# A two-layer graph kernel: own orders for its first and last four pairs, and shared banks

**Profiler page.** One profiled execution on the slowest core, in us unless ns is written; L12 is line 12 of the kernel. 1 busy time (PEld: TensorE's weight loads), 2 busy tenths in 40 slices (PEclk: granted clock), 3 DMA queues, 4 the chain that ended last, 5 costly groups with the idle time before them and its releaser, 6 DMA issues.

```text
span 656.3 us, 14737 instructions
## 1 busy us (share of the span) xinstructions
PE 638.7 (97%) x4272; PEld 590.3 (90%) x4272; DVE 554.9 (85%) x2190; ACT 509.6 (78%) x1220; POOL 214.5 (33%) x476
## 2 busy tenths in 40 slices
PE   7799999999999999999999999999999999999995
PEld 7589999999999999999999999999999999999874
DVE  3678888888888888888888888888888888888874
ACT  3587888888888878788888888887878888888762
POOL 3442333233233233233323323323323322332340
PEclk8999999999999999999999999999999999999998
DMA  6212322321222222222232232223122223222101
GB/s 184 65 49 82 96 73 74 96 80 64 96 84 70 86 96 64 80 96 71 73 96 80 64 96 82 68 90 95 64 81 96 67 77 96 79 65 81 37 29 49
DMA packets 54442, 52.03 MB, mean 79 GB/s; under 512 B 3731, under 2 KB 54422, under 8 KB 54422
## 3 DMA queue, kind: packets, MB, share of 16 engines
q1 hardware_dynamic: 54422, 51.79, 25.0%
HBM read 35.00 MB, written 16.78 MB: 79 GB/s over the span
## 4 chain that ended last, share of the span: by engine, by line
PE 93%; ACT 2%; DVE 1%; POOL 1%; SPq 1%; DMA 1%; issue 1%; POOLq 0%; DVEq 0%; ACTq 0%
PE DD L586 17%; PE DD L596 14%; PE A L586 14%; PE CC L586 9%; PE DD L591 9%; PE T L601 8%; PE A L591 7%; PE CC L591 5%; PE A L702 4%; PE A L721 2%; PE T L662 2%; PE CC L731 1%; PE T L609 1%; DMA bk_f<-w_bk_dram 1%; POOL rstd L309 1%
## 5 line engine op out<-in xcount | busy, mean ns | idle before, releaser
L289 POOL TENSOR_TENSOR vareps<-mv,eps_c 128x4 f32<-128x4 f32 x68 | 13.6, 200 | 318.7 <-DVE mv L501 318.7
L586 PE MATMUL DD<-w_hi,h_hi 128*128 128x512 f32 x256 | 106.8, 417 | 0.0
L325 POOL TENSOR_TENSOR p_lo<-p2s,p_hi 128x512 fp32r<-128x512 f32 x64 | 76.6, 1197 | 77.6 <-DVE alpha L545 77.6
L586 PE MATMUL DD<-w_lo,h_hi 128*128 128x512 f32 x256 | 100.9, 394 | 0.0
L586 PE MATMUL A<-w_hi,h_hi 128*128 128x384 f32 x256 | 92.7, 362 | 0.0
L371 ACT ACTIVATE qkvs<-A 128x768 f32<-128x768 f32 x64 | 52.1, 813 | 45.5 <-PE A L591 45.5
L586 PE MATMUL A<-w_lo,h_hi 128*128 128x384 f32 x256 | 86.9, 340 | 0.0
L591 PE MATMUL DD<-w_hi,h_lo 128*128 128x512 f32 x256 | 80.7, 396 | 0.0
L601 PE MATMUL T<-ident,xn 128*128 128x128 f32 x512 | 76.9, 273 | 1.2 <-ACT xn L398 1.0
L398 ACT ACTIVATE xn<-x1s,nmr,rstd 128x256 f32<-128x256 f32 x128 | 71.6, 627 | 3.3 <-POOL nmr L318 3.3
L601 PEld LDWEIGHTS T<-ident,xn 128*128 128x128 f32 x512 | 61.5, 141 | 11.6 <-issue 2.7
(11 more groups left out here) (98 smaller groups left out, 1840.7 us busy)
## 6 DMA issues: line engine op xcount, KB each, us to landing
xs<-x_dram SPq DMA_DIRECT2D x64, 256.0 KB, 2.6
adjs<-adj_dram SPq DMA_DIRECT2D x64, 256.0 KB, 2.6
out_dram<-x1s SPq DMA_DIRECT2D x64, 256.0 KB, 2.2
w_f<-w_wk_dram SPq DMA_DIRECT2D x3, 256.0 KB, 5.3
w_f<-wv_t_dram SPq DMA_DIRECT2D x1, 256.0 KB, 4.3
wvt_f<-w1v_t_dram SPq DMA_DIRECT2D x1, 256.0 KB
w_f<-wqk_t_dram SPq DMA_DIRECT2D x1, 128.0 KB, 2.6
aw_f<-w_aw_dram SPq DMA_DIRECT2D x1, 2.0 KB
```

What stands on the lines that cost most here:

```text
L325: pool.tensor_tensor(out=p2_lo[:, :, :], in0=p2s[:, :, 0:D], in1=p2_hi[:, :, :].bitcast(F32), op=ALU.subtract).then_inc(p2_lo_ready, 1)
L586: nc.tensor.matmul(out_, h_hi[:, c, g], w[:, c], start=(c == 0 and n == 0), stop=False)
```

**Starting point.**

| what | before |
|---|---|
| time, median of 3 runs | 658.17 us (657.68 to 658.86) |
| time of the profiled execution | 658.15 us |
| its span | 656.3 us |
| TensorE matmuls busy | 638.7 us (97%), 4272 instructions |
| VectorE busy | 554.9 us (85%) |
| ScalarE busy | 509.6 us (78%) |
| GpSimd busy | 214.5 us (33%) |
| DMA | 52.03 MB, mean 79 GB/s |
| chain that ended last | TensorE 93% of the span |

**Task.**

```python
h = relu(layernorm(x))
q, k = split(h @ W_qk.T); v = h @ W_v.T            # 64, 64 and 256 wide
w = softmax(sum((q @ k.T) / 8 * adj, axis=-1), axis=nodes)
x = x + w * v
h = relu(layernorm(x))
Xw = h @ Wv + bv; sj = Xw @ aw[:d]; si = Xw @ aw[d:]
alpha = adj * exp(leaky_relu(sj[None, :] + si[:, None] + ab, 0.2))
T = alpha / (sum(alpha, axis=-1) + 1e-12)
H = h @ Wk[0] + bk[0] + (T @ h) @ Wk[1] + bk[1] + (T @ (T @ h)) @ Wk[2] + bk[2]
x = x + relu(H)
```

**Change tried.** The loop's step keeps its order on every engine. In front of it and behind it stand lists of their own for each engine (`fill` for the first four pairs, with the step in which pair 4's norm belongs; `drain` for the last four). In the fill, layer 0 of pairs 0 and 2 uses bank DD instead of A, and in the drain the pairs 61 and 63 use bank A for layer 1 instead of DD. h0 and h1 get two buffers, qkv four instead of two. The fold of the attention weights goes to bank CC and behind the first pair's scores. The score column is 2 wide instead of 128. The loads at the start have a new order. The core of the diff, with the lists of the fill, and of the drain that of TensorE:

```diff
-def over_steps(eng, pairs, step):
-    last = pairs + 4
+    def landed(self):
+        return self.base * (16 // RING) + 16 * (self.j // RING + 1)
+    def normed(self, layer):
+        if layer == 1:
+            return 5 if self.number(0) else self.base + (self.j + 6)
+        return self.base + (self.j + (1 if self.number(0, 1, 2, 3) else 2))
+def over_pairs(eng, pairs, fill, step, drain):
     lo, hi = 2 * RING, (pairs - 3) // RING * RING
-    for s in range(FIRST, lo):
-        step(Step(s // RING * RING, s % RING, pairs, True))
+    fill([Pair(0, s, pairs, True) for s in range(RING + 4)])
+    for s in range(RING, lo):
+        step(Pair(s // RING * RING, s % RING, pairs, True))
     with eng.Fori(lo // RING, hi // RING) as turn:
         for j in range(RING):
-            step(Step(turn * RING, j, pairs, False))
-    for s in range(hi, last):
-        step(Step(s // RING * RING, s % RING, pairs, True))
+            step(Pair(turn * RING, j, pairs, False))
+    for s in range(hi, pairs):
+        step(Pair(hi, s - hi, pairs, True))
+    drain([Pair(hi, s - hi, pairs, True) for s in range(pairs - RING, pairs)])
...
-        qkvs = sb("qkvs", [P, 2, G, QKV])
+        qkvs = sb("qkvs", [P, RING, G, QKV])
...
-        h0_hi, h0_lo = sb("h0_hi", [P, C, G, N], F32R), sb("h0_lo", [P, C, G, N], F32R)
-        h1_hi, h1_lo = sb("h1_hi", [P, C, G, N], F32R), sb("h1_lo", [P, C, G, N], F32R)
+        h0_hi, h0_lo = sb("h0_hi", [P, 2, C, G, N], F32R), sb("h0_lo", [P, 2, C, G, N], F32R)
+        h1_hi, h1_lo = sb("h1_hi", [P, 2, C, G, N], F32R), sb("h1_lo", [P, 2, C, G, N], F32R)
...
-        wcol = sb("wcol", [P, P])
+        wcol = sb("wcol", [P, G])
...
+        def layer0_bank(p):
+            return DD if p.number(0, 2) else A
+        def layer1_bank(p):
+            return A if p.number(PAIRS - 3, PAIRS - 1) else DD
+        def sj_row(p, g):
+            return A[:, g, 0:N] if p.exists(3) else T0t[:, g]
...
+            def fill(p):
+                wk_v = w1_wk.rearrange("k (c p) e -> k p c e", p=P)
+                load_x(p[0])
+                sp.dma_start(w0_f[:, :, 0:E2], wqk_t.rearrange("(c p) e -> p c e", p=P)).then_inc(w0_in, 16)
+                sp.dma_start(w0_f[:, :, E2:QKV], wv_t.rearrange("(c p) e -> p c e", p=P)).then_inc(w0_in, 16)
+                load_x(p[1])
+                load_adj(p[0])
+                load_x(p[2])
+                load_adj(p[1])
+                load_x(p[3])
+                sp.dma_start(wvt_f[:, :, :], w1v_t.rearrange("(c p) e -> p c e", p=P)).then_inc(fold_in, 16)
+                sp.dma_start(aw_f[:, :, :], w1_aw.rearrange("(c p) t -> p c t", p=P)).then_inc(fold_in, 16)
+                sp.dma_start(bv_f[:, :], w1_bv[:, :]).then_inc(fold_in, 16)
+                sp.dma_start(ab_f[:, :], w1_ab.rearrange("(a o) -> a o", a=1).broadcast_to([P, 1])
+                             ).then_inc(fold_in, 16)
+                sp.dma_start(bk_f[:, :], w1_bk[:, :]).then_inc(fold_in, 16)
+                sp.dma_start(w2_f[:, :, 0:D], wk_v[2]).then_inc(w2_in, 16)
+                for k in range(2):
+                    sp.dma_start(w01_f[:, :, k * D:(k + 1) * D], wk_v[k]).then_inc(w01_in, 16)
+                load_adj(p[2])
+                load_adj(p[3])
+                load_x(p[4])
+                load_x(p[5])
+                load_x(p[6])
+                load_adj(p[4])
...
+            def step(p):
+                var_eps(p.at(-2).normed(1), layers(p))
+                logit_bias(p.at(-3))
+                wait_normalised(p)
+                normaliser(p.at(-2).normed(1), layers(p))
+                split_p2(p.at(-3))
+            def fill(p):
+                for q in range(4):
+                    normalise0(p[q])
+                pool.wait_ge(w_hi, 2)
+                pool.tensor_tensor(out=w2_lo[:, :, :], in0=w2_f[:, :, :], in1=w2_hi[:, :, :].bitcast(F32),
+                                   op=ALU.subtract).then_inc(w_lo, 1)
+                normalise1(p[0])
+                pool.wait_ge(w_hi, 3)
+                pool.tensor_tensor(out=w01_lo[:, :, :], in0=w01_f[:, :, :], in1=w01_hi[:, :, :].bitcast(F32),
+                                   op=ALU.subtract).then_inc(w_lo, 1)
+                normalise0(p[4])
+                step(p[3])
...
+            def fill(p):
+                act.wait_ge(w0_in, 32)
+                act.activation(w0_hi[:, :, :], w0_f[:, :, :], ACT.Copy).then_inc(w_hi, 1)
+                norm_x(p[0])
+                split_h0(p[0])
+                norm_x(p[1])
+                split_h0(p[1])
+                save_qkv(p[0])
+                norm_x(p[2])
+                split_h0(p[2])
+                save_qkv(p[1])
+                softmax_exp(p[0])
+                norm_x(p[3])
+                split_h0(p[3])
+                act.wait_ge(w2_ready, 1)
+                act.activation(w2_hi[:, :, :], w2_f[:, :, :], ACT.Copy).then_inc(w_hi, 1)
+                save_qkv(p[2])
+                softmax_exp(p[1])
+                act.wait_ge(w01_in, 32)
+                act.activation(w01_hi[:, :, :], w01_f[:, :, :], ACT.Copy).then_inc(w_hi, 1)
+                save_qkv(p[3])
+                norm_x1(p[0])
+                softmax_exp(p[2])
+                split_h1(p[0])
+                norm_x(p[4])
+                save_p2(p[0])
+                split_p2(p[0])
+                exps(p[0])
+                split_h0(p[4])
+                norm_x1(p[1])
...
+            def fill(p):
+                statistics0(p[0])
+                moments(1, p[0], None)
+                split_w0()
+                statistics0(p[1])
+                moments(2, p[1], None)
+                split_h0(p[0])
+                statistics0(p[2])
+                moments(3, p[2], None)
+                split_h0(p[1])
+                statistics0(p[3])
+                moments(4, p[3], None)
+                scores(p[0])
+                split_h0(p[2])
+                score_max(p[0])
+                score_bias(p[0])
+                fold_attention_constants()
+                softmax(p[0])
+                scores(p[1])
+                split_h0(p[3])
+                read_softmax(p[0])
+                make_x1(p[0])
+                statistics1(p[0])
+                score_max(p[1])
+                score_bias(p[1])
+                moments(5, None, p[0])
+                softmax(p[1])
+                scores(p[2])
+                read_softmax(p[1])
+                score_max(p[2])
+                score_bias(p[2])
+                make_x1(p[1])
+                statistics0(p[4])
+                moments(6, p[4], None)
+                split_h1(p[0])
+                statistics1(p[1])
+                softmax(p[2])
+                statistics0(p[5])
+                moments(7, p[5], p[1])
+                scores(p[3])
+                read_softmax(p[2])
+                make_x1(p[2])
+                edge_weights(p[0])
+                score_max(p[3])
+                split_h0(p[4])
+                score_bias(p[3])
...
+            def qkv_hi(p, g):
+                bank = layer0_bank(p)
+                if g == 0:
+                    if p.number(0):
+                        pe.wait_ge(w_lo, 1)
+                    if p.number(2, 3):
+                        pe.wait_ge(w_ready, p.done(-2))
+                    elif p.exists(-4):
+                        pe.wait_ge(w_ready, p.done(-1))
+                        pe.wait_ge(exps_ready, p.done(-4))
+                    pe.wait_ge(h0_hi_ready, p.done())
+                weigh_hi(bank[:, g, 0:QKV], g, h0_hi[:, p.slot(2)], w0_hi, w0_lo)
...
+            def scores_to_rows(p):
+                if p.exists(-3):
+                    pe.wait_ge(p2_hi_ready, p.done(-3))
+                elif p.exists(-1):
+                    pe.wait_ge(wexp_ready, p.done(-1))
+                pe.wait_ge(w_ready, p.done())
+                nc.tensor.transpose(CC[0:G, 1, 0:N], wcol[:, :], ident[:, :]).then_inc(wt_done, 1)
...
+            def logits_to_rows(p):
+                if p.exists(3):
+                    pe.wait_ge(w_ready, p.done(3))
+                elif not p.exists(4):
+                    pe.wait_ge(tt_lo_ready, p.done(-1))
+                pe.wait_ge(p2_saved, p.done())
+                for g in range(G):
+                    last = nc.tensor.transpose(sj_row(p, g), p2s[:, g, SJ:SJ + 1].broadcast_to([P, P]), ident[:, :])
+                last.then_inc(sjt_done, 1)
+            def first_weights(p, g):
+                bank = layer1_bank(p)
+                if p.number(0):
+                    pe.wait_ge(w_ready, 3)
+                    pe.wait_ge(w_lo, 3)
+                if p.number(PAIRS - 3):
+                    pe.wait_ge(exps_ready, p.done(-1))
+                elif p.number(PAIRS - 2, PAIRS - 1):
+                    pe.wait_ge(hb_ready[g], p.done(-2))
+                elif p.exists(-1):
+                    pe.wait_ge(hb_ready[g], p.done(-1))
+                weigh_hi(bank[:, g], g, h1_hi[:, p.slot(2)], w01_hi, w01_lo)
```

(153 more changed lines are left out.)

717 lines of the change are left out of this document (370 added, 347 removed).

**Forecast.** TensorE was taken to bound the middle of the kernel alone, with gains only where it is not full. 658.2 less 5.0 for the front and 2.5 for the end gave 650.7 us, range 646.5 to 654.5.

**Outcome.** The edit cost 1.1% of the run time.

| what | before | after |
|---|---|---|
| median of the runs on one chip | 658.4 us (657.68 to 658.86) | 665.34 us (663.52 to 666.98) |
| ratio | | 1.0106 [1.0074, 1.0138] |
| profiled execution, its span | 658.15, 656.3 us | 663.52, 661.7 us |
| TensorE busy | 638.7 us (97%) | 637.7 us (96%) |

The change makes the kernel 1.1% slower. TensorE's matmuls, 4272 as before, are busy for 1.0 us less, and it waits more. The first fence holds stretches of the kernel after, with the columns of the earlier trace rows and 23 to 38 us as well.

What follows compares the result with a forecast made beforehand.

Steps and rivals of the forecast that it cites:

- The loop is worth nothing either way: Middle of the kernel, full of matmuls: second h0 and h1 buffers, four qkv buffers and narrower score column count as zero.
- The drain gives 2.5 us: End of the kernel: with two banks the last pairs' weights fill TensorE's gaps instead of waiting behind the hops; 2.5 us credited.
- The fill gives 5.0 us: Front, 7.90 to 45.00 us: four interleaved pairs give TensorE work during one pair's normaliser and softmax; 5.0 of 8.5 us credited.
- The 2.21 us wait for the last bias: Front: this wait stands ahead of the first pair's projections; the change puts that fold behind them.
- the early half clock: Front, 13 to 17 us: granted clock 0.61, near the lower level; at full clock 1.6 us more could be had.
- The tail behind the last logits stays: End: exponentials, edge weights, two hops and store after the last logits, 12.5 us to the end of the span, unchanged.
- The strongest way to slower: Front: new fixed orders make an engine wait, say 1 us for each of four pairs; near 662 us; slower given 0.06.

**Why the prediction was wrong.**

The forecast was 650.7 us; the kernel took 665.3. The main cause is the drain's order: with the old fill and the new drain the kernel took 663.2 us against 658.2, 5.0 of the 7.1 us, and one move in VectorE's list took 3.8 of them back. The forecast read idle time of TensorE as time to be won, at both ends, and put no price on the work of the other engines that ends each of them.

- **The loop is worth nothing either way.** Right. With the old lists put back and only the buffers and the narrow score column kept, 657.5 us; 45 to 60 us stays full of matmuls.
- **The drain gives 2.5 us.** This step failed, and its sign with it: it costs 5.0 us. The forecast counted the idle time of TensorE between 620 and 640 us as room that two banks would open. But the new lists put the third weight of the next pair ahead of the second hop on TensorE, so that TensorE stands at it, and on VectorE they put the low part of h1, which that product needs, behind the edge weights, bias and statistics of three other pairs. TensorE waited 2.8 us for a split of 0.66 us whose input had been there for 2.65. From the logits of pair 60 to those of pair 63 it took 28.7 us instead of 25.9. With the split right behind the edge weights the wait was 1.09 us and the kernel took 659.5 us. With all lists of the drain reordered and the two banks kept it took 657.8 us, as before the change: the order was the loss, not the use of two banks. In some executions the half clock follows this wait; where a trace shows it, the last logits come 1.4 us later still.
- **The fill gives 5.0 us.** This step failed too: with the new fill alone the kernel took 660.4 us, 2.2 us more than before. The 5.0 us were credited out of 8.5 us in which TensorE was idle or slow at the front. But the end of the fill is set by pair 0's chain through the other engines: scores, softmax, x1 (layer 0 added to its input, on VectorE), statistics, norm, transposes, split of h1. The 2.21 us wait for the last bias was gone, and in the trace of the changed kernel the early half clock too; still pair 0's third weights began at 32.87 us, before at 32.80. The chain was no shorter. TensorE ran ahead with projections until 23.3 us, then waited 2.70 us for pair 1's softmax, which stands behind pair 0's x1 and statistics in VectorE's list, and 1.75 and 1.51 us for pair 0's norm and split. With pair 1's softmax moved behind the next projections on TensorE the kernel took 659.9 us, no clear gain, and the last of these waits grew to 2.2 us.
- **What made the fill longer.** Two costs that the forecast did not have. The clock fell to half behind the waits, 0.50 from 30.3 to 36 us, and from pair 0's third weights to its first weights it took 5.2 us instead of 3.3; with fillers (small matmuls whose result nobody reads) in the waits the new fill took 658.3 us, 2.1 less. And GpSimd's weight splits now ran beside x1 of pairs 0 and 1, which took 1.75 and 1.80 us instead of 0.88; with the splits out of the way the new fill took 658.6 us, 1.8 less. Both together gave 657.1 us, 3.3 less; that it is less than their sum lies within the noise. Then pair 0's weights began at 32.80 and 36.08 us, just as in the kernel before: of the 5.0 us nothing shows there, and 0.9985 [0.9973, 0.9997] is all that the runs show. The early half clock came back in 5 of 11 traces of this fill (0.66 from 13 to 17 us with the new fill alone), so that part of the credit is not sure either.
- **The tail behind the last logits stays.** Right: 12.7 us before, 12.8 after.
- **The strongest way to slower** named the right mechanism, engines waiting in line in the new orders, with 662 us. It placed it in the front and left the drain unchanged, where the larger part arose.

The Trainium skill, "SBUF — State Buffer", section "SBUF: two separate sides", says that VectorE and GpSimd share a port pair as an exclusive lock, which the instruction that starts first holds to its end; this bears on VectorE instructions with two inputs in SBUF and GpSimd's that read SBUF. The traces agree: in a reordered fill an x1 of 0.88 us took 3.00 us beside a split that took 2.65, and its second half ended 0.28 us behind that split. The Trainium skill, "TensorE: Matmul & The Clock Gate", section "HAM oscillation — how this bites in real kernels", tells of a kernel in which waits between bursts send the array back to its half rate, so that the next burst starts cold. The fill's trace agrees, with 0.42 us for a matmul of 0.29; in the drain the same wait of 2.8 us was followed by the half rate in one trace and not in another.

The gain that was forecast exists in part. With the fill ordered by pair 0's chain and the drain by the next pair's split, and ten fillers, the kernel took 654.7 us, 0.995 [0.9931, 0.9968] of the kernel before.

Left open: which of the other moves gives the last 1.7 us of the drain (659.5 with one move, 657.8 with all), what the second bank is worth by itself, how much of the reordered fill's gain is the clock and how much x1, and what makes the clock fall after the drain's wait, and early in the fill, in some executions only.

**What to carry to other kernels.**

Idle time of the bounding engine in a fill or drain is a gain only if the chain that ends it gets shorter: follow the first pair through every engine's list, and price each entry that stands ahead of its own. Where an engine issues in order, put the short operation that the bounding engine waits for next ahead of longer work of other pairs, and check that the two engines' lists agree on which pair goes first. One-off work on GpSimd belongs where VectorE's two-input operations are not, and fillers shorter than a wait that can't be avoided are worth trying: 19 of them gave 2.1 us, 52 that overran the waits cost 3.8.

**What the runs showed of the hardware.**

- VectorE's x1 and GpSimd's split of a weight do not slow each other by a share; one waits for the other. An x1 of 0.88 us took 1.75, 1.80, 3.00 and 3.22 us beside splits of 1.3 to 2.7 us, and each time it ended 0.3 to 0.7 us behind a split.
- In the fill of the changed kernel the granted clock was 1.00 from 23 to 26.7 us, 0.62 from there to 30.3 and 0.50 from 30.3 to 36, behind waits of 2.70 and 1.75 us with little work between. Nineteen fillers kept it at 1.00 from 23 to 38 us and gave 2.1 us back.
- The same lists do not always get the same clock. One wait of 2.8 us in the drain left the clock at full in one trace (0.29 us for a matmul of 258 columns) and at half in another (0.42 us); runs of that drain with the old fill lay between 662.6 and 667.4 us. From 13 to 17 us the same fill had 1.00 in one trace and 0.66 in another.
